# GpSimd mixes the taps of points 3 and 4 in a tuned GroupNorm and 3x3 convolution

**Profiler page.** One profiled execution on the slowest core, in us unless ns is written; L12 is line 12 of the kernel. 1 busy time (PEld: TensorE's weight loads), 2 busy tenths in 40 slices (PEclk: granted clock), 3 DMA queues, 4 the chain that ended last, 5 costly groups with the idle time before them and its releaser, 6 DMA issues.

```text
span 2723.3 us, 39280 instructions
## 1 busy us (share of the span) xinstructions
PE 2675.1 (98%) x15428; PEld 1514.2 (56%) x15428; DVE 2552.7 (94%) x2740; ACT 2132.3 (78%) x1875; POOL 225.7 (8%) x272
## 2 busy tenths in 40 slices
PE   4899999999999999999999999999999999999999
PEld 3555555555555555555555555555555555555555
DVE  8899999999999999999999999999999999999997
ACT  7887787777877877877778778778778787787773
POOL 1100000000000000000000000000000000000000
PEclk8999999999999999999999999999999999999999
DMA  5776675665665766756756657667566566576653
GB/s 156 153 176 142 147 175 128 157 172 115 171 168 117 177 145 140 176 128 154 173 116 171 167 119 177 147 138 173 131 155 172 115 171 167 118 177 147 138 116 93
DMA packets 75056, 406.98 MB, mean 149 GB/s; under 512 B 8304, under 2 KB 8816, under 8 KB 41968
## 3 DMA queue, kind: packets, MB, share of 16 engines
q0 software_dynamic: 37840, 135.55, 37.4%
q1 hardware_dynamic: 37152, 270.81, 26.3%
HBM read 136.58 MB, written 134.22 MB: 99 GB/s over the span
## 4 chain that ended last, share of the span: by engine, by line
PE 95%; ACT 1%; DVE 0%; issue 0%; DVEq 0%; ACTq 0%
PE prod L497 71%; PE prod L510 24%; ACT xn L286 0%; ACT xn L270 0%; ACT v_hi L307 0%; DVE xbuf L779 0%; DVE xbuf L771 0%; DVE sumdiff L727 0%; DVE item L646 0%; DVE item L650 0%; DVE diff L707 0%; ACT first L314 0%; ACT v_lo L303 0%; DVE sumdiff L726 0%; DVEq L42 0%
## 5 line engine op out<-in xcount | busy, mean ns | idle before, releaser
L497 PE MATMUL prod<-v_hi,u_hi 128*128 128x504 f16 (+1 forms) x3072 | 1166.3, 380 | 5.2 <-DVE v_lo L678 4.2
L497 PE MATMUL prod<-v_hi,u_lo 128*128 128x504 f16 (+1 forms) x3072 | 1166.3, 380 | 0.0
L497 PE MATMUL prod<-v_lo,u_hi 128*128 128x504 f16 (+1 forms) x3072 | 1166.3, 380 | 0.0
L303 ACT ACTIVATE v_lo<-item 128x2048 f16<-128x2048 f32 x255 | 486.8, 1909 | 311.3 <-DVE item L653 188.4
L510 PE MATMUL prod<-v_hi,ue_hi 128*128 128x256 f16 x2048 | 558.4, 273 | 7.6 <-issue 2.8
L510 PE MATMUL prod<-v_lo,ue_hi 128*128 128x256 f16 x2048 | 558.3, 273 | 0.0
L510 PE MATMUL prod<-v_hi,ue_lo 128*128 128x256 f16 x2048 | 558.3, 273 | 0.0
L497 PEld LDWEIGHTS prod<-v_hi,u_lo 128*128 128x128 f16 x3072 | 301.0, 98 | 362.8
L497 PEld LDWEIGHTS prod<-v_hi,u_hi 128*128 128x128 f16 x3072 | 301.0, 98 | 362.1 <-issue 4.4
L497 PEld LDWEIGHTS prod<-v_lo,u_hi 128*128 128x128 f16 x3072 | 301.0, 98 | 355.7
L307 ACT ACTIVATE v_hi<-item 128x2048 f16<-128x2048 f32 x255 | 484.2, 1899 | 0.0
(11 more groups left out here) (117 smaller groups left out, 2330.0 us busy)
## 6 DMA issues: line engine op xcount, KB each, us to landing
xbuf<-in_x_dram SPq DMA_DIRECT2D x128, 1024.0 KB, 6.3
out_dram<-xbuf SPq DMA_DIRECT2D x128, 1024.0 KB, 4.3
v_lo<-item POOLq DMA_DIRECT2D x255, 512.0 KB, 6.2
xbuf<-in_L_conv_weight_dram SPq DMA_DIRECT2D x1, 1152.0 KB, 5.1
item<-in_L_conv_weight_dram SPq DMA_DIRECT2D x1, 1152.0 KB, 7.5
ue_lo<-xbuf POOLq DMA_DIRECT2D x2, 256.0 KB, 4.5
u_lo<-v_lo POOLq DMA_DIRECT2D x1, 384.0 KB, 5.0
u_lo<-sumdiff POOLq DMA_DIRECT2D x1, 384.0 KB, 6.5
```

What stands on the lines that cost most here:

```text
L303: nc.scalar.activation(v_lo[:, k, :], item[:, k % 2, :], ACT.Copy, scale=-1.0).then_inc(nhi_ready, 1)
L497: ins = nc.tensor.matmul(bank[:, :, o0:o1], w[:, 2 * k + b, col:col + P], v[:, ci, :, b, o0 + kw - 1:o1 + kw - 1], start=(n == 0), stop=(n ...
```

**Old kernel.**

| what | us |
|---|---|
| time, median of 3 runs | 2725.84 (2725.55 to 2727.38) |
| profiled execution, its own time | 2725.12 |
| its span in the trace | 2723.3 |
| TensorE (PE) busy | 2675.1 (98%) |
| VectorE (DVE) busy | 2552.7 (94%) |
| ScalarE (ACT) busy | 2132.3 (78%) |
| GpSimd (POOL) busy | 225.7 (8%) |
| 0 to 42.5 us: PE, DVE, ACT, POOL busy | 11.22, 34.82, 29.32, 1.17 |
| 100 to 2700 us: PE busy | 2596.80 |

**Reference program.**

```
# x: (32, 256, 64, 64) f32, weight: (256, 256, 3, 3) f32
def _gn(v, G=32, eps=1e-5):            # GroupNorm over 8 channels x 64 x 64
    g = v.reshape(B_, G, C_ // G, H_, W_)
    m = jnp.mean(g, axis=(2, 3, 4), keepdims=True)
    s = jnp.var(g, axis=(2, 3, 4), keepdims=True)
    return ((g - m) / jnp.sqrt(s + eps)).reshape(v.shape)
x = x + conv3x3(_gn(x), weight)        # by FFT, padding 1, as a plain convolution
```

**Change tried.** GpSimd, idle after its constants, gets four operations on 128 x 1536 f32 values: the sum of taps 0 and 2 (`even`), twice tap 1 (`twice`, in the space of `ue_lo`), and their sum and difference (`fours`). The difference overwrites tap 1, so it waits for VectorE's third mix. VectorE loses its three operations on `even` and `fours`, and goes from its mixes for points 1 and 2 to the variance. ScalarE waits on a new semaphore, `fours_mixed`, before it reads `fours`.

```
+        twice = ue_lo[:, :, :, :].rearrange("p l k n -> p (l k n)").bitcast(f32)[:, 0:UCOL]
...
+            pool.wait_ge(wt_ready, 9)
+            pool.tensor_tensor(even, wT[0], wT[2], ALU.add).then_inc(even_ready, 1)
+            pool.tensor_scalar(twice, wT[1], 2.0, None, ALU.mult).then_inc(even_ready, 1)
+            pool.wait_ge(even_ready, 2)
+            pool.tensor_tensor(fours[0], even, twice, ALU.add).then_inc(fours_mixed, 1)
+
+            pool.wait_ge(mixed, 3)
+            pool.tensor_tensor(fours[1], even, twice, ALU.subtract).then_inc(fours_mixed, 1)
...
-            act.wait_ge(mixed, 5)
+            act.wait_ge(fours_mixed, 1)
             high_weights(u_hi[:, 2, :], fours[0], 1.0)
...
-            act.wait_ge(mixed, 6)
+            act.wait_ge(fours_mixed, 2)
             high_weights(u_hi[:, 3, :], fours[1], 1.0)
...
             nc.vector.tensor_tensor(mix[0], mix[0], w1, ALU.subtract).then_inc(mixed, 1)
-            nc.vector.tensor_tensor(even, w0, w2, ALU.add).then_inc(mixed, 1)
-            dve.wait_ge(mixed, 4)
-            nc.vector.scalar_tensor_tensor(fours[0], w1, 2.0, even, ALU.mult, ALU.add).then_inc(mixed, 1)
-            dve.wait_ge(mixed, 5)
+            dve.wait_ge(mixed, 3)
             variance(0)
-            nc.vector.scalar_tensor_tensor(fours[1], w1, -2.0, even, ALU.mult, ALU.add).then_inc(mixed, 1)
             make_gain(0)
```

More of the change, by code:

```diff
@@ L114, in groupnorm_conv3x3_residual @@
         mixed = sem("mixed")
+        even_ready = sem("even_ready")
+        fours_mixed = sem("fours_mixed")
         end_mix = sem("end_mix")
```

**After the run.** The kernel needs nearly the same time, 0.24% more.

The changed kernel takes 2732.64 us (median of 12 runs, 2732.18 to 2734.97); in the same session the kernel before took 2726.58 us (12 runs). The ratio is 1.0024, 95% interval 1.0015 to 1.0033; by the medians it is 6.1 us slower. Of the 12 runs of the kernel before six lie near 2725.6 and six near 2727.4 us, so that their median falls between two groups; from the lower of them to the lower group of the changed kernel (nine runs, 2732.18 to 2732.78) it is 6.9 us. The profiled execution took 2732.64 us, its span is 2730.9 us, against 2725.12 and 2723.3 us before; of these 7.5 us about 0.6 were there before the change acts, since in this execution TensorE turned the weight more slowly (two sets of 16 transposes took 3.65 and 2.54 us instead of 3.31 and 2.01).

What follows compares the result with a forecast made beforehand. TensorE is busy 98% of the span, but the change acts in the head's chain before the first product. Holds of 2.7 + 3.5 less 1.8 us gain give 4.4 us later: 2730.2 us, range 2723.5 to 2732.8.

Steps and rivals of the forecast that it cites:

- the price of the turns: Head: GpSimd operations and VectorE's with two SBUF operands take turns, holding VectorE 2.7 plus 3.5 us; given six in ten.
- first term: Head: GpSimd's sum of taps 0 and 2, begun at 20.8, holds the negative mean to 24.3, 2.7 us late.
- second term: Head: GpSimd's last mix, begun after VectorE's, falls on variance and gain and holds them up to 3.5 us.
- within 0.2%: Whole kernel: forecast case of a time within 0.2% of the kernel before, chance 0.73; slower had 0.24.
- A shift of the head is a shift of the end: From the first product (42.74 us) on, order is untouched, so the end shifts by about the head's shift.
- The free gain of 1.8 us: Head, VectorE loses three operations of about 1.75 us: variance 1.0 us earlier, gain about 0.8 more.
- GpSimd's results are off the path, at most 3.5 us for each operation: GpSimd's four operations: at most 3.5 us each, from 20.8 ending at 34.8, before the first read at 41.24.

**Why the prediction was wrong: the first hold was sized at half.**

**The main cause.** GpSimd's four operations hold VectorE's in the head. From the last copied tap to the ready gain VectorE took 13.58 us before (20.74 to 34.32) and 20.50 with the change (21.32 to 41.82): 6.92 us more. With the change, but GpSimd's four operations left out, it took 11.36 us (20.98 to 32.34). So the new order of VectorE's program gives 2.22 us, and GpSimd's work costs 9.14, in three places:

- Two small steps of the mean, the scale step and the negative mean, 0.18 and 0.16 us by themselves, took 3.16 and 2.90. The first ended with GpSimd's first operation (24.86 and 24.83), the second within its second (28.04, of 24.81 to 28.90). That is 5.72 us, which go straight into the squares.
- The second mix took 4.88 us instead of 1.76. Most of that lies under ScalarE's squares, but the variance, which waits for both, began 0.68 us after the squares (35.77 to 36.45) instead of 0.12: 0.56 us.
- The scale step of the variance took 3.03 us instead of 0.18: 2.85 us.

In device time, the kernel with GpSimd's operations left out took 2723.73 us, 2.0 below the kernel before (2725.74), and its first product came at 40.76 us; with them it took 2732.64 us and the first product came at 50.24 (42.74 before).

**The step that failed: the price of the turns.** The prediction let the two engines take turns, which is right, but let only VectorE's operations with two operands in SBUF be held. Its first term was one hold of 2.7 us, by GpSimd's first operation, on the negative mean; it measured 5.72. Two things were missed. A tensor_scalar with one operand is held too, and the scale step stands two operations ahead of the negative mean. And a hold does not empty the way for the rest: the scale step ended at 24.86, GpSimd had begun its second operation at 24.81, and the negative mean ran into that. The second term, up to 3.5 us on variance and gain, measured 2.85. The hold on the mix was not in the sum; it measured 0.56.

So the sum was 2.7 + 3.5 - 1.8 = 4.4 us, and the trace shows 5.72 + 0.56 + 2.85 - 2.22 = 6.9. Two smaller errors, 0.65 us too much for the second hold and 0.4 too little for the free gain, hid part of the first. The measured ratio, 1.0024, lies over 0.2%, where within 0.2% was forecast as likeliest; its interval (1.0015 to 1.0033) reaches to both sides of that line and is clear of 1.

The Trainium skill, page "SBUF — State Buffer", section "Who interferes with whom", names both cases of a hold: a VectorE instruction with two SBUF inputs against a GpSimd instruction that reads SBUF, and tensor_scalar in a two-port mode against any GpSimd instruction. The runs agree, though none shows in which mode the scale steps ran. With GpSimd only filling the same places, three mixes took 1.75 to 1.76 us and the negative mean 0.16, while scale steps of 32 or 2 elements took 1.10 to 1.30 instead of 0.17 or 0.18.

**A shift of the head is a shift of the end: right.** First product, first product of point 3 and last gather are all 7.50 us later in the profiled executions of the two kernels.

**The free gain of 1.8 us: right, a little small.** It is 2.22 us in the trace with GpSimd's work left out: 0.94 up to the start of the variance, where the prediction had 1.0, and 1.28 from there to the gain, where it had 0.8.

**GpSimd's results are off the path, at most 3.5 us for each operation: right as to the path.** The results were there at 33.01 and 39.92, ScalarE read the first at 48.75. Two of the four operations took 3.42 us; the others took 4.09 and 4.02, and the last result came at 39.92 rather than by 34.8, since the fourth operation waited 3.49 us for VectorE's third mix. With the operations cut in six pieces each, the last result came at 54.84 us and ScalarE did wait for it, 7.29 us. The prediction gave GpSimd's work a length of its own; in fact it is held as VectorE's is.

**Ruled out.** That the hold on the mean is the whole story: with GpSimd's start put behind the negative mean, the squares came as early as before (21.87) and the kernel still took 2732.13 us, because two mixes (4.89 and 4.66 us) and two steps of the variance (2.81 and 3.08 us) were held instead. That the new order of VectorE's program costs something: without GpSimd's operations the median is 2.0 us lower (ratio 0.9994, interval 0.9985 to 1.0003) and the first product 2.0 us earlier.

**Open.** Why the negative mean and the first mix went on at 28.0 us, while the record of GpSimd's second operation ends at 28.90, no run here tells. The same shows with GpSimd's start put behind the negative mean: the third mix ended at 33.12, so with its own 1.76 us it went on at about 31.4, and the record of GpSimd's second operation ends at 32.38.

**What to carry to other kernels.**

Before work is moved to an idle GpSimd, look at what VectorE runs meanwhile. Here operations on GpSimd that read SBUF held VectorE's operations with two operands and its tensor_scalar steps for as long as they ran, however small these were, so a chain of 0.2 us steps beside operations of 3.4 us paid the long time at more than one step (3.16 and 2.90 us in a row). Add up the holds step by step in the order of the program, rather than once for each chain. Starting GpSimd later or cutting its work in pieces moved the wait here and did not remove it; the gain of the reordering (2 us) was there only with that work out of the stretch.

**What the runs showed of the hardware that was not expected.**

A step of two elements is held like a large one: with GpSimd started behind the negative mean, a tensor_scalar on 128 x 2 elements took 3.08 us instead of 0.17.

A fall of TensorE's granted clock took back a gain of the head. In its profiled execution (2725.57 us) the kernel with GpSimd's operations left out was no faster than the kernel before (2725.12 us), though its first product came 2.0 us earlier. TensorE there, by stretches of time (us, busy and count, granted clock, DMA share, GB/s):

```profile
80.00:90.00 10.00, 9.29 (x60) 0.66 0.72 188
...
130.00:140.00 10.00, 9.15 (x59) 0.83 0.59 78
```

After a wait of 2.84 us that ended at 79.08, and again after one of 1.94 us that ended at 130.85, products of 256 columns took 0.42 us instead of 0.27 for some microseconds: TensorE was at the lower level of its clock (1.2 GHz) for part of these stretches, whose mean granted clock was 0.66 and 0.83 of full speed. The first end items of the kernel (its products of 256 columns) began 1.96 us ahead of the kernel before (74.78 against 76.74) and ended 0.22 us ahead; after the second ones it was 0.35 us behind, and so was the last gather (2715.20 against 2714.85). In the profiled execution of the kernel before the clock stayed at 1.00 behind like waits of 2.82 and 1.94 us.
